# Attention scores of a feed-forward block from three bfloat16 parts or from two float32r parts in two row halves

**Trace summary.** How to read it: one execution, slowest core, us unless ns; L and a number is a source line. 1 busy time by engine, 2 the same in 40 slices (tenths; PEclk the granted TensorE clock), 3 DMA queues, 4 the chain that set the end, 5 groups by cost and what they waited for, 6 DMA issues and landing times. The chain is left out here.

```text
span 634.4 us, 22293 instructions; the slowest of 8 cores (627.7 to 634.4 us)
## 1 busy us (share of the span) xinstructions
PE 572.0 (90%) x6603; PEld 369.9 (58%) x6603; DVE 418.2 (66%) x898; ACT 453.9 (72%) x1049; POOL 191.0 (30%) x553
## 2 busy tenths in 40 slices
PE   5699889999999999688999887799899999999994
PEld 3457656666666666324556563356566676666663
DVE  4367657777777775448878843367667777677763
ACT  1277658898888888446567553188878888888884
POOL 5232222342424221046444200232322423242210
PEclk9789989999999999997999999889999999999998
DMA  3545460131413110011112000531311313131100
GB/s 92 72 92 91 130 170 17 46 60 23 76 23 76 27 28 3 2 37 51 48 33 51 18 2 19 62 71 26 70 24 28 73 23 74 28 77 26 24 8 19
DMA packets 57041, 30.44 MB, mean 48 GB/s; under 512 B 43744, under 2 KB 54112, under 8 KB 56800
## 3 DMA queue, kind: packets, MB, share of 16 engines
q1 hardware_dynamic: 55200, 28.62, 20.8%
q10 hardware_dynamic: 1728, 0.39, 0.6%
HBM read 6.18 MB, written 0.26 MB: 10 GB/s over the span
## 5 line engine op out<-in xcount | busy, mean ns | idle before, releaser
L660 DVE TENSOR_REDUCE ffn_neg_max<-ffn_score 128x1 f32<-128x512 f32 x384 | 256.5, 688 | 107.0 <-PE ffn_score L421 105.6
L574 ACT ACTIVATE ffn_probs<-ffn_shifted 128x512 f32<-128x512 f32 x384 | 228.7, 596 | 18.8 <-PE ffn_shifted L441 12.1
L441 PE MATMUL ffn_shifted<-queries,keys 128*128 128x128 bf16 x1536 | 150.4, 220 | 8.1 <-ACT queries L582 4.5
L421 PE MATMUL ffn_score<-keys,queries 96*128 96x512 bf16 x384 | 149.4, 389 | 6.8 <-DMA queries<-ffn_q_parts 6.2
L441 PEld LDWEIGHTS ffn_shifted<-queries,keys 128*128 128x128 bf16 x1536 | 97.5, 98 | 48.7 <-issue 25.3
L793 POOL TENSOR_TENSOR ffn_neg_parts<-ffn_neg_max,zero 128x2 bf16<-128x2 f32 x192 | 37.4, 195 | 279.8 <-DVE ffn_neg_max L660 279.6
L454 PE MATMUL ffn_mix<-ffn_probs,values 128*32 128x128 f32 x3072 | 104.5, 277 | 2.5 <-ACT ffn_mixed L589 1.2
L454 PEld LDWEIGHTS ffn_mix<-ffn_probs,values 128*32 128x32 f32 x3072 | 79.7, 110 | 14.5 <-issue 8.3
L582 ACT ACTIVATE queries<-ffn_neg 4x256 bf16<-4x256 f32 x192 | 72.4, 377 | 6.5 <-PE ffn_neg L429 1.8
L421 PEld LDWEIGHTS ffn_score<-keys,queries 96*128 96x128 bf16 x384 | 37.8, 98 | 29.7 <-issue 26.8
L797 POOL TENSOR_TENSOR ffn_neg_parts<-ffn_neg_max,ffn_neg_parts 128x2 bf16<-128x2 f32 x192 | 37.4, 195 | 28.3 <-POOL ffn_neg_parts L793 1.3
(11 more groups left out here) (149 smaller groups left out, 754.3 us busy)
## 6 DMA issues: line engine op xcount, KB each, us to landing
keys<-ffn_k_parts SPq DMA_DIRECT2D x72, 128.0 KB, 3.7
queries<-ffn_q_parts SPq DMA_DIRECT2D x276, 32.0 KB, 2.0
fold_given<-in_cells SPq DMA_DIRECT2D x6, 513.5 KB, 5.8
aw_weights<-in_attention_weights SPq DMA_DIRECT2D x1, 2048.0 KB, 12.0
a_q_swap<-a_q_raw SPq DMA_DIRECT2D x28, 64.0 KB, 2.0
a_k_swap<-a_k_raw SPq DMA_DIRECT2D x28, 64.0 KB, 2.0
aw_tables<-in_rope SPq DMA_DIRECT2D x1, 512.0 KB, 13.5
queries<-ffn_q_parts ACTq DMA_DIRECT2D x12, 32.0 KB, 5.3
```

The costliest lines, as they stand in the source:

```text
L421: pe.matmul(score_bank[:, item % SCORE_BANKS, :], queries[t % R][0:TERM_ROWS, h, q * P:(q + 1) * P], keys[c % 2][0:TERM_ROWS, h, :], start ...
L441: mm = pe.matmul(shifted_bank[:, k, at * RB:(at + 1) * RB], keys[t // R % 2][:, h, j * P:(j + 1) * P], queries[t % R][:, h, :], start=True ...
L574: act.activation(probs[g % CHAIN][:, h, j:j + count, :].rearrange("p j q -> p (j q)"), shifted_bank[:, k, :], ACT.Exp).then_inc(exp_done, 1)
L660: dve.tensor_reduce(neg_max[n % 4][:, k:k + 1], score_bank[:, item % SCORE_BANKS, :], AX.X, ALU.max, negate=True).then_inc(max_done, 1)
```

**Timings so far.**

- time, median of 3: 639.22 us (635.75 to 639.28)
- the profiled execution: 635.98 us, span 634.4 us on the slowest core
- TensorE busy: 572.0 us, 90%
- ScalarE busy: 453.9 us, 72%
- VectorE busy: 418.2 us, 66%
- GpSimd busy: 191.0 us, 30%
- mean granted TensorE clock, 8 cores: 0.972 to 0.983

**Task.**

```python
x = x + 0.5 * ffn(layernorm(x))      # six cells, below
x = x + attention(layernorm(x))      # 16 heads of 64, rotary, causal
x = x + 0.5 * ffn(layernorm(x))      # the same weights again

for c in range(6):                   # the cells of ffn; D = 128, H = 8 heads of 16
    q = ew[c, 0] * (nodes[in_q] @ We[eq] + be[eq])
    k = ew[c, 1] * (nodes[in_k] @ We[ek] + be[ek])
    v = ew[c, 2] * (nodes[in_v] @ We[ev] + be[ev])
    scores = (q @ Wq[c]) . (k @ Wk[c]) / 4          # per head, 512 x 512, not causal
    ctx = softmax(scores) @ (v @ Wv[c])
    nodes[c] = act_w[c] * (ctx @ Wo[c]) + q
```

**Patch.**

- Queries and keys are split into two float32r parts each; three products of parts (48 rows) and two rows for the maximum fit in 64 rows. Head 2s lies in rows 0 to 63, head 2s + 1 in rows 64 to 127, and every score and shifted score is a product over one such half.
- A shifted product follows five items behind its score (an odd number), directly behind a score in the other half.
- The rows of the maximum are placed by two copies, one on ScalarE for the even head, one on VectorE for the odd head; GpSimd clears these rows ahead of a new tile, and no longer splits queries and keys.
- Mixes, key and value projections are cut into chunks and put one at a time between the items.

```diff
-Q_PART = (0, 0, 0, 1, 1, 2)
-K_PART = (0, 1, 2, 0, 1, 0)
-PARTS = 3
-TERM_ROWS = DH * len(Q_PART)
-SHIFT_AT = TERM_ROWS
-SHIFT_ROWS = 2 * HU
-ROWS = 128
-TURN_LAG = 2
-EXP_LAG = 3
-TOKENS0_AT = 4
-TOKENS_AT = 4
-HEADS_AT = 7
-NODE_AT = 9
-Q_AT = 12
-K_AT = 6
-V_AT = 2
-OUT_AT = 2
-SUM_AT = 10
-FOLD_AT = 1
-Q1_AT = 0
-Q1_STEP = 4
+Q_PART = (0, 0, 1)
+K_PART = (0, 1, 0)
+PARTS = 2
+TERM_AT = (0, DH, 3 * DH)
+SHIFT_AT, SHIFT_ROWS = 2 * DH, 2
+TILE = P // HU
+HP = H // HU
+ITEMS = HU * N
+LAG = 5
+TURN_AT = 3
+MIX_AT = 5 + LAG
+EVEN_TOKENS_AT = MIX_AT + 4
+ODD_TOKENS_AT = MIX_AT + 7
+HEADS_AT = MIX_AT + 9
+NODE_AT = MIX_AT + 11
+Q_AT = MIX_AT + 13
+PIECES_AT = (7, 7, 8, 9)
+Q1_STEP = 2
...
-        self.queries = [sb(f"queries{p}", [ROWS, H, RB], BF16) for p in range(R)]
-        self.keys = [sb(f"keys{p}", [ROWS, H, S], BF16) for p in range(2)]
+        self.queries = sb("queries", [P, R, HP, RB], F32R)
+        self.keys = [sb(f"keys{p}", [P, HP, S], F32R) for p in range(2)]
+        self.neg_parts = sb("neg_parts", [P, 4, P], BF16)
         self.values = [sb(f"values{p}", [P, CH, H, 2 * DH]) for p in range(2)]
...
+        for g in (GROUPS * t, GROUPS * t + 1):
+            usual = (0, 1, 2, 2, 4 if g == GROUPS * t else 3)
+            *quarters, tokens = late.get(g, usual)
+            for j in range(CH):
+                at(GROUP * g + MIX_AT + quarters[j], "mix", g, j)
+            at(GROUP * g + MIX_AT + tokens, "tokens", g)
+        at(first + 9 + 2 * delay, "heads", t)
+        at(first + 11 + delay, "node", t)
...
             for part in range(PARTS):
                 queue.wait_ge(ready[part], i + 1)
                 for n in range(len(order)):
-                    if order[n] == part:
-                        queue.dma_start(dst[n * DH:(n + 1) * DH, :, :], parts[:, part, :]).then_inc(placed, 16)
+                    for a in range(HU):
+                        if order[n] == part:
+                            row = TILE * a + TERM_AT[n]
+                            queue.dma_start(dst[row:row + DH, :, :].bitcast(F32), parts[a::HU, part, :].bitcast(F32))\
+                                .then_inc(placed, 16)
...
-            def scores(n, k):
+            def scores(item):
+                n, k = divmod(item, HU)
                 t, s = divmod(n, SLOTS)
-                c, item = t // R, 2 * n + k
+                c = t // R
                 if s == 0 and k == 0:
                     pe.wait_ge(q_placed[t % R], PLACE * (c + 1))
+                    pe.wait_ge(shifts_cleared, HU * (1 + max(0, t - R + 1)))
                     if t % R == 0:
                         pe.wait_ge(k_placed[c % 2], PLACE * (c // 2 + 1))
                 wait(pe, max_done, item - SCORE_BANKS + 1)
-                h, q = (s * HU + k, 0) if CS == 1 else (s, k)
-                pe.matmul(score_bank[:, item % SCORE_BANKS, :], queries[t % R][0:TERM_ROWS, h, q * P:(q + 1) * P],
-                          keys[c % 2][0:TERM_ROWS, h, :], start=True, stop=True).then_inc(scores_ready, 1)
+                pe.matmul(score_bank[:, item % SCORE_BANKS, :], queries[t % R][tile_rows(k), s, :],
+                          keys[c % 2][tile_rows(k), s, :], start=True, stop=True).then_inc(scores_ready, 1)
             def turn(n):
                 pe.wait_ge(neg_split, n + 1)
-                wait(pe, neg_placed, n)
-                for q in range(CS):
-                    mm = pe.matmul(neg_rows[:, q * P:(q + 1) * P],
-                                   neg_parts[n % 4][:, q, :, :].rearrange("p a h -> p (a h)"), sh.ident_h[:, :],
-                                   start=True, stop=True)
-                mm.then_inc(neg_turned, 1)
-            def shifted(n, k):
-                t = n // SLOTS
-                wait(pe, exp_done, 2 * n + k - 1)
-                if k == 0:
-                    pe.wait_ge(neg_placed, n + 1)
-                for at, (h, j) in enumerate(piece(n, k)):
-                    mm = pe.matmul(shifted_bank[:, k, at * RB:(at + 1) * RB],
-                                   keys[t // R % 2][:, h, j * P:(j + 1) * P], queries[t % R][:, h, :],
-                                   start=True, stop=True)
+                for a in range(HU):
+                    wait(pe, neg_placed[a], n)
+                pe.matmul(neg_turn, neg_parts[n % 4], sh.ident_h[:, :], start=True, stop=True).then_inc(neg_turned, 1)
+            def shifted(item):
+                n, k = divmod(item, HU)
+                t, s = divmod(n, SLOTS)
+                wait(pe, exp_done, item - 1)
+                pe.wait_ge(neg_placed[k], n + 1)
+                for j in range(CH):
+                    mm = pe.matmul(shifted_bank[:, k, j * RB:(j + 1) * RB],
+                                   keys[t // R % 2][tile_rows(k), s, j * P:(j + 1) * P],
+                                   queries[t % R][tile_rows(k), s, :], start=True, stop=True)
                 mm.then_inc(shifted_ready, 1)
-            def mix(g):
+            def mix(g, j):
                 c = g // GROUPS // R
-                pe.wait_ge(exp_done, 2 * GROUP_SLOTS * (g + 1))
-                pe.wait_ge(v_ready, c + 1)
-                wait(pe, mixed_ready, g)
-                for j in range(CH):
-                    for h in range(GROUP):
-                        mm = pe.matmul(mix_out[32 * h:32 * h + 32, :],
-                                       values[c % 2][:, j, GROUP * (g % GROUPS) + h, :], probs[g % CHAIN][:, h, j, :],
-                                       start=(j == 0), stop=(j == CH - 1), skip_group_check=True)
-                mm.then_inc(mix_done, 1)
-            def job(kind, i):
+                if j == 0:
+                    pe.wait_ge(exp_done, GROUP * (g + 1))
+                    wait(pe, mixed_ready, g)
+                pe.wait_ge(v_ready, v_count(c, j))
+                for h in range(GROUP):
+                    mm = pe.matmul(mix_out[32 * h:32 * h + 32, :],
+                                   values[c % 2][:, j, GROUP * (g % GROUPS) + h, :], probs[g % CHAIN][:, h, j, :],
+                                   start=(j == 0), stop=(j == CH - 1), skip_group_check=True)
+                if j == CH - 1:
+                    mm.then_inc(mix_done, 1)
+            def job(kind, i, j=0):
...
-            for p in range(POSITIONS):
-                if p < N:
-                    scores(p, 0)
-                if p < EXP_LAG:
+            for item in range(len(jobs)):
+                if item < ITEMS:
+                    scores(item)
+                if 0 <= item - LAG < ITEMS:
+                    shifted(item - LAG)
+                if item < LAG:
                     fill(pe, sh, spare, FILL_SCORE)
-                for j in jobs[p][0]:
-                    job(*j)
-                if 0 <= p - EXP_LAG < N:
-                    shifted(p - EXP_LAG, 0)
-                if p < N:
-                    scores(p, 1)
-                if p < EXP_LAG:
-                    fill(pe, sh, spare, FILL_SCORE)
-                if 0 <= p - TURN_LAG < N:
-                    turn(p - TURN_LAG)
-                if 0 <= p - EXP_LAG < N:
-                    shifted(p - EXP_LAG, 1)
-                for j in jobs[p][1]:
-                    job(*j)
-                for j in jobs[p][2]:
-                    job(*j)
-                for g in mixes[p]:
-                    mix(g)
+                n, odd = divmod(item - TURN_AT, HU)
+                if odd == 0 and 0 <= n < N:
+                    turn(n)
+                for kind, *i in jobs[item]:
+                    if kind == "mix":
+                        mix(*i)
+                    else:
+                        job(kind, *i)
             if x_out is None:
                 fill(pe, sh, spare, FILL_END)
...
             def place_neg(n):
                 t, s = divmod(n, SLOTS)
                 act.wait_ge(neg_turned, n + 1)
-                wait(act, shifted_ready, 2 * SLOTS * (t - R + 1))
-                act.activation(queries[t % R][SHIFT_AT:SHIFT_AT + SHIFT_ROWS, s * HU:(s + 1) * HU, :],
-                               neg_rows.unsqueeze(1).broadcast_to([SHIFT_ROWS, HU, RB]), ACT.Copy)\
-                    .then_inc(neg_placed, 1)
+                act.activation(queries[t % R][shift_rows(0), s, :], neg_turn[shift_rows(0), :], ACT.Copy)\
+                    .then_inc(neg_placed[0], 1)
...
+            def place_neg(n):
+                t, s = divmod(n, SLOTS)
+                dve.wait_ge(neg_turned, n + 1)
+                dve.tensor_copy(queries[t % R][shift_rows(1), s, :], neg_turn[shift_rows(1), :])\
+                    .then_inc(neg_placed[1], 1)
...
                 elif kind == "q":
                     dve.wait_ge(q_first, i + 1)
-                    wait(dve, q_third, i - R + 1)
-                    dve.scalar_tensor_tensor(out=q_left[i % R][:, :], in0=q_product_bank(i), scalar=bias(i // R, F_Q_BIAS),
+                    dve.scalar_tensor_tensor(out=q_parts[i % R][:, 1, :], in0=q_product_bank(i), scalar=bias(i // R, F_Q_BIAS),
```

(205 more changed lines are left out.)

139 lines of the change are left out of this document (62 added, 77 removed).

**Outcome.** Change in run time: +63.7%.

| | before | after |
|---|---|---|
| time, median of 4 each | 637.65 us (635.75 to 639.28) | 1042.66 us (1041.47 to 1043.85) |
| ratio, 95% interval | | 1.637 (1.631 to 1.643) |
| profiled execution / its span | 635.98 / 634.4 us | 1043.85 / 1042.3 us |
| TensorE busy | 572.0 us, 90% | 988.8 us, 95% |
| VectorE, ScalarE busy | 66%, 72% | 47%, 43% |

The account below looks back on a forecast made before the run. TensorE was taken to bound the feed-forward blocks at 1.08 us per item; with ScalarE then pacing, 0.97 to 0.99 was expected. 384 items times 0.10 us gave 38 us less: 602 us, range 578 to 655.

Parts of the forecast that it names:

- Score and shifted products together at 0.25 us: Feed-forward items on TensorE: side by side in two row halves, both cost 0.25 us instead of 0.44 or more.
- loads at half rate: TensorE: if float32r columns or weight loads run at half rate, about 1.0 us per item, only some 20 us saved.
- TensorE falls to 0.85 us per item, and ScalarE sets the pace: Feed-forward blocks: TensorE drops to some 0.85 us per item; ScalarE at 0.90 then sets the pace, 0.97 to 0.99 expected.
- The attention between the blocks stays as it is: Attention between the two feed-forward blocks: claimed unchanged.
- The copy of the maxima on ScalarE becomes 0.1 us smaller: ScalarE in feed-forward blocks: copy of 377 ns for two items shrinks, estimated 0.1 us, leaving 0.90 us per item.
- The case in which it ends slower: float32r with 128 moving columns at float32 rate: TensorE 1.45 us per item, about 780 us; slower by over 1%: chance 0.26.

**Why the prediction was wrong.**

**The main cause is TensorE's clock.** The forecast of 602 us priced every step at the full clock that the kernel before shows, and no term of it asked whether the new stream would be granted it. The changed kernel ran both feed-forward blocks at 0.50 of full speed (1.2 GHz), 2.26 us per item. With 136 extra bfloat16 products that hold the clock or bring it back where it falls, and the rest of the work unchanged, it took 744.06 us at a clock of 0.97 to 0.98 in place of 1043.85 us at 0.58: 300 of the 408 us between the two profiled kernels.

The clock first falls at a wait of TensorE that both kernels have (3.1 us before, 3.9 us after, for the first queries), and the kernel before regains it some 10 us later. The changed one does not, on any of its eight cores, in either block. What takes that away is float32r and half rows together: with bfloat16 in the halves the clock came back each time (0.94 to 0.96 on average, 678.2 us), with float32r over all 128 rows as well (0.93 to 0.96, 774.56 us), but not with float32r over 64 rows, side by side (1042.66 us) or one behind the other (1214.45 us). The line between the two is not sharp: over all rows one return took some 40 us, and with two extra bfloat16 products ahead of every item of the changed stream one core was at 0.50 for over 80 us before it had the clock back. The Trainium skill (TensorE: Matmul & The Clock Gate, "What's actually happening") says that the default is the throttled clock and that activity releases it. These traces agree in that extra products brought it back; but the busy time of a profile is not that activity, for TensorE was busy 119.03 of 120 us at 0.50. Nor is 0.50 the stream's only state: once at 1.00 it stayed there for 240 us. What the chip counts for float32r in half rows the runs do not show.

**Score and shifted products together at 0.25 us: mis-sized.** They do run side by side. At full clock the pair took 0.59 us, more than the 0.44 us of the kernel before, which has them one behind the other. The float32 rate is not the reason: over full rows four float32r products of 128 columns took 0.40 us, not the 0.90 of that rate, and bfloat16 in the same halves took 0.32 us for the pair (starts 155.08 and 155.40). The weight load stands out: at full clock its record is 97 ns long for bfloat16 in the kernel before, 186 ns for float32r in half rows, 190 ns over full rows, and 197 ns for float32 in the kernel before. The Trainium skill (TensorE: Matmul & The Clock Gate, "Weight-path perf modes") says that the fast load needs a type that is not FP32; the records agree if float32r counts as FP32 there. The forecast had named loads at half rate, but gave them about 1.0 us per item; the item took 1.30. Long loads alone do not give 0.59 us, since over full rows the four products with such loads took 0.40. In half rows they take longer: at half clock four of them took 0.88 us behind a score in the same half and 1.01 us by themselves behind a wait, of the 1.05 us of the pair. How the 0.27 us between float32r and bfloat16 in the halves divides into loads and the rest was not isolated.

**TensorE falls to 0.85 us per item, and ScalarE sets the pace: wrong at either clock.** The forecast's own terms (1.08 less 0.44 plus 0.25) give 0.89. At full clock the item takes 1.30 us against 1.08 before. The starts account for the 0.22: 0.15 for the pair (0.59 less 0.44), and 0.07 for the mix. The forecast gave the mixes in chunks no price. A mix of four heads in one run took 1.02 us; cut into two quarters and a half it takes 0.36, 0.36 and 0.57, 1.29 us, or 0.07 more per item. Over 384 items 0.22 us are 84 us; with some 30 us of extra products (136 at 0.22 us) that is 114 us, near the 108 us by which the kernel with these extra products stays above the one before. ScalarE waits for shifted products throughout (28.6 us of 120 at full clock), and TensorE is busy 118.8 of the same 120.

**The attention between the blocks stays as it is: nearly.** From the last exponential of the first block to the first row maximum of the second it was 148.6 us before and 154.9 after.

**The copy of the maxima on ScalarE becomes 0.1 us smaller: right.** 268 ns in place of 377, but ScalarE does not set the pace after the change, so it gives nothing.

**The case in which it ends slower: right side, wrong mechanism.** It named four float32r products of 128 columns at the float32 rate, 1.45 us per item and 780 us. (Its own terms, 1.08 less 0.44 plus 0.90, give 1.54 us and some 814 us.) The rate was not that, and the time lay 263 us above the 780. That the direction was among the cases named was luck as far as the clock goes: no case had it.

**What to carry to other kernels.**

Before a change of format or array rows on a TensorE-bound kernel, look at where the kernel before loses its clock and what brings it back: a stream that does not bring it back runs at the low clock for all that follows, here 2.26 us per item in place of 1.30. Look at the granted clock first when a kernel is slower by more than its instructions explain. And price the weight load for each product of few columns, and the fixed cost of each run of products when one is cut into chunks.

**What was not expected of the hardware.**

- The same instruction stream ran for 240 us at 1.00 and for 340 us at 0.50 in one execution, 1.30 and about 2.3 us per item. There a wait of 1.3 us stood where it fell; in another execution it fell during the same folding products, with no wait of 0.2 us or more in the 15 us before.
- At 0.50 TensorE shows 99% busy; at that clock busy time says nothing of what it gets done.
- Score and shifted products side by side in two row halves (0.59 us at full clock) were only a little cheaper than one behind the other over full rows (0.74 us). At half clock four half-row products by themselves took 1.01 of the pair's 1.05 us, so the short products set the length. Over full rows four take only 0.40 us at full clock; why half rows are longer is open.
